# One layer stack on one core: the order of ScalarE's work in a step of the final stage

## The chip, the cores and the metric

The kernel runs on one core of a Trainium2 chip. The metric is the device time of one execution in microseconds; several executions are taken and their median is quoted. A trace of one execution, taken by the hardware profiler, gives each engine's instructions with their starts and durations.

Five engines work side by side, each through its own list of instructions in order: TensorE (PE in the rows; its weight loads are PEld), VectorE (DVE), ScalarE (ACT), GpSimd (POOL) and SyncE (SP, which issues DMAs here). They meet at semaphores: an instruction waits until a count is reached, and another raises it.

## The reference, cut to what matters

32 sequences of 64 tokens with 128 features pass four layers, each added to its input: an autocorrelation attention, a mixture of eight experts with two chosen per token, a masked cross attention, and a linear adapter. The change lies in the last two, which are one stage of the kernel:

```python
def _L1_xattn_ref(Q, K, V, pad_mask, ...):
    q = Q @ Wq + bq; k = K @ Wk + bk; v = V @ Wv + bv
    scores = jnp.einsum('bqd,bkd->bqk', q, k) * scale
    scores = jnp.where(pad_mask == 0, -1e9, scores)
    out = jnp.einsum('bqk,bkd->bqd', jax.nn.softmax(scores, axis=-1), v)
    return _layernorm(out @ Wo + bo, g0, beta0)
...
x = x + _L0_ffn_ref(_layernorm(x), ...)
x = x + _L1_xattn_ref(_layernorm(x), ctx, ctx, mask, ...)
x = x + _L1_ffn_ref(_layernorm(x), W, b, ids, weights)
```

Three deviations (reciprocal square roots of a variance) are needed per group of tokens: of x2 (the rows after the experts), of the attention's output, and of x3 (the rows after the attention).

## The kernel before, in words

The 2048 tokens are 16 tiles of 128, handled two at a time: eight groups, g = 0 to 7. The final stage is a pipeline written out by hand. In step k the engines work on several groups at once: group k is gathered from the experts and scored, group k-1 gets its softmax and its weighted values, group k-3 goes through the adapter, and group k-4 is finished. All order inside an engine is the order in which the program lists the calls; semaphores alone tie the engines together.

In a step k (3 to 6; the first steps leave out what has no group yet) the engines do, in order:

- **TensorE**: `scores(k)`: transposes of x2 (line 1163), the sum of x2 and an offset into bank 2 (1169, 1170), the centred rows (1175), the scores (1181); `turn_x3` (1190) and `offset_x3` (1197, 1198) of group k-3; `turn_p(k-1)`, the transposes of the probabilities (1206); `adapter(k-3)` (1214); `weighted(k-1)`, the weighted values (1223).
- **ScalarE**: `squared(k-2)` (791) over the weighted values of group k-2; `turned_x2(k)`, the copy of the transposed rows (799) and of the sum in bank 2 (801); `squared_x2(k)` (806); `turned_x3(k-3)` (823); `exponentials(k-1)` (830); `offset_x3(k-3)`, the copy of bank 2 (838); `turned_p(k-1)`, the copy of the transposed probabilities (844); `seeds(k)` (813, 816).
- **VectorE**: the gated rows of group k in two passes (1598), with `lack(k-1)` (1570) between the passes; four short operations that refine the seeds into deviations (1575 to 1589); `scaled_scores(k-1)` (1612); `attended(k-3)` (1623); `peak(k-1)` (1618); sums and moments of x3 (1635, 1639); `finished(k-4)` (1665); and three variances (1654, 1657, 1650), the last of which raises the semaphore for the seeds.
- **GpSimd** issues the gathers of expert rows (597) and, for the steps from 6 on, makes the deviations itself by a power (604).

The seeds are a first estimate of a deviation. One exponential of the variance's bits gives the estimate for all variances of the step at once, one square gives half of its square, and VectorE refines both. `seeds(k)` waits for the variances of step k, and `lack(k)`, which VectorE runs in step k+1, waits for the seeds. Only steps 0 to 5 have seeds (`SEEDED = 6`).

The probabilities' copy waits for TensorE's transposes, those for the exponentials; the weighted values wait for that copy. Bank 2 is shared: TensorE's sum of x2 in step k+1 waits until ScalarE has copied the offset of group k-3 out of it, and `finished(k-3)` in the next step reads that copy.

Of the kernel before, what the change touches and what calls it, by code (L numbers as in the profile page):

```python
# [48 lines left out]
SEEDED = 6  # L49
# [55 lines left out]
def build(nc, x, ctx, mask, Wq0, bq0, Wk0, bk0, Wv0, bv0, Wo0, bo0, wg, w1, b1, w2, b2,  # L105
          Wq1, bq1, Wk1, bk1, Wv1, bv1, Wo1, bo1, g0, beta0, WA, bA, ids, weights, consts, out):
    es = ExitStack()
    with es:
# [345 lines left out]
        def live_rows(k):  # L454
            return slice(0, 3 if k > 2 else 2 if k == 2 else 1)
# [166 lines left out]
        def _(act):  # L622
# [165 lines left out]
            def squared(g):  # L788
                act.wait_ge(s_pv, g + 1)
                for t in range(PER):  # L790
                    last = act.activation(square_g[:, g % 2, t, :], bank[4 + 2 * (g % 2)][:, 2 * t * D:(2 * t + 1) * D],
                                          ACT.Square, scale=float(D) ** -0.5, accum_out=squares[:, g % 2, t:t + 1])
                last.then_inc(s_squared, 1)

            def turned_x2(g):
                act.wait_ge(s_x2T, g + 1)
                if g > 0:
                    act.wait_ge(s_scr, g)
                act.activation(x2T_g[:], bank[0][:, 0:GC], ACT.Copy).then_inc(s_x2T_ev, 1)  # L799
                act.wait_ge(s_off2, g + 1)  # L800
                act.activation(tiles(x2b_all, g), pair(bank[2][:, 0:GC]), ACT.Copy).then_inc(s_x2b_ev, 1)

            def squared_x2(g):
                act.wait_ge(s_x2c, g + 1)
                for t in range(PER):
                    last = act.activation(square2_g[:, t, :], bank[0][:, GC + t * P:GC + (t + 1) * P],
                                          ACT.Square, scale=float(D) ** -0.5, accum_out=squares2[:, g % 2, t:t + 1])
                last.then_inc(s_square2, 1)

            def seeds(k):  # L810
                rows = live_rows(k)
                act.wait_ge(s_var3, k + 1)
                act.activation(near3[:, k, rows, :], ve3[:, k, rows, :].bitcast(I32), ACT.Exp,
                               bias=seed_bias, scale=SEED_SCALE).then_inc(s_near3, 1)
                act.wait_ge(s_near3, k + 1)
                act.activation(half3[:, k, rows, :], near3[:, k, rows, :], ACT.Square, scale=0.5 ** 0.5
                               ).then_inc(s_half3, 1)

            def turned_x3(g):
                act.wait_ge(s_x3T, g + 1)  # L820
                if g > 0:
                    act.wait_ge(s_ad, g)
                act.activation(x3T_g[:], bank[5][:, 0:GC], ACT.Copy).then_inc(s_x3T_ev, 1)

            def exponentials(g):
                act.wait_ge(s_scr_max, g + 1)
                if g > 0:
                    act.wait_ge(s_pT, g)
                for t in range(PER):
                    last = act.activation(p_g[:, t, :], sc_g[:, g % 2, t, :], ACT.Exp, bias=nmax[:, g % 2, t:t + 1],  # L830
                                          accum_out=psums[:, g % 2, t:t + 1])
                last.then_inc(s_p_ok, 1)

            def offset_x3(g):
                act.wait_ge(s_off3, g + 1)
                if g > 1:
                    act.wait_ge(s_fin, g - 1)
                act.activation(x3b_g[:, g % 2], pair(bank[2][:, 0:GC]), ACT.Copy).then_inc(s_x3b_ev, 1)

            def turned_p(g):  # L840
                act.wait_ge(s_pT, g + 1)
                if g > 0:
                    act.wait_ge(s_pv, g)
                act.activation(pT_g[:], bank[1][:, 0:GC], ACT.Copy).then_inc(s_pT_ev, 1)  # L844

            act.activation(warm[:, 0:1], warm[:, 1:2], ACT.Exp)
            for k in range(LAST):
                if k > 1:
                    squared(k - 2)
                turned_x2(k)  # L850
                squared_x2(k)
                if k > 2:
                    turned_x3(k - 3)
                if k > 0:
                    exponentials(k - 1)
                if k > 2:
                    offset_x3(k - 3)
                if k > 0:
                    turned_p(k - 1)
                if k < SEEDED:  # L860
                    seeds(k)

            squared(LAST - 2)
            turned_x2(LAST)
# [920 lines left out]
```

## Time and profile before

| what | value |
|---|---|
| median of 3 executions | 225.07 us (223.81 to 225.35) |
| the profiled execution's own time | 226.54 us |
| its span, first to last instruction | 224.7 us |
| busy: PE / PEld / DVE / ACT / POOL | 82% / 65% / 63% / 53% / 53% |
| matmuls in the profile | 1161 |
| mean granted TensorE clock | 0.947 of full speed |
| first transposes of the final stage | 162.36 us after the span's start |

The span is what the rows are read in: a row's start is counted from the first instruction. The time of an execution is longer, since it holds what lies ahead of and behind the instructions. A busy share is an average over the whole span; the final stage is its last part, some 62 us.

### The profile page before, as it was taken

How to read it: one execution, taken by the hardware profiler on the slowest of the kernel's cores; microseconds unless marked ns; L12 is line 12 of the kernel's file. 1: busy time of each engine (PE TensorE's matmuls, PEld its weight loads, DVE VectorE, ACT ScalarE, POOL GpSimd, SP SyncE). 2: the span in 40 equal slices, each digit the busy share in tenths (PEclk: the TensorE clock that was granted, in tenths of full speed). 3: DMA queues.
4: the chain of work that ended last, by engine and by line, in shares of the span. 5: the costliest groups of instructions: out<-in, count | busy, mean ns of one | idle time of the engine just before them, and what ended most of it. 6: DMA issues, size and time to landing. Idle time of an engine off the chain costs nothing.

```text
span 224.7 us, 4217 instructions
## 1 busy us (share of the span) xinstructions
PE 184.9 (82%) x1161; PEld 145.9 (65%) x1161; DVE 140.6 (63%) x606; ACT 119.7 (53%) x353; POOL 120.1 (53%) x134
## 2 busy tenths in 40 slices
PE   7888899998887878897999999980178798897970
PEld 2577799997886766757667866770156566565740
DVE  4776788899877894366465442260244478788771
ACT  2468889876445695442543454342044666665720
POOL 5223025445566467778778777403777777504330
PEclk9999999999999999999999999999555799999996
DMA  6949993100000001122322232211112122200011
GB/s 224 276 103 288 323 307 149 26 23 26 25 23 28 26 0 50 47 64 65 96 73 60 66 105 82 60 35 58 53 52 54 51 54 55 72 23 23 28 46 47
DMA packets 19769, 18.36 MB, mean 82 GB/s; under 512 B 2544, under 2 KB 16166, under 8 KB 19622
## 3 DMA queue, kind: packets, MB, share of 16 engines
q1 hardware_dynamic: 17370, 13.40, 19.7%
q0 software_dynamic: 2368, 4.73, 7.9%
q8 instruction: 8, 0.13, 0.3%
q14 instruction: 11, 0.09, 0.1%
q10 hardware_dynamic: 12, 0.00, 0.0%
HBM read 13.93 MB, written 4.19 MB: 81 GB/s over the span
## 4 chain that ended last, share of the span: by engine, by line
PE 48%; POOL 13%; issue 11%; DVE 10%; ACT 9%; DMA 4%; DVEq 3%; SPq 0%; POOLq 0%; ACTq 0%
PE bank L1127 11%; PE bank L1115 9%; POOL xr_g L576 5%; PE bank L886 3%; POOL y_all L597 3%; ACT p_g L830 2%; POOL h_g L566 2%; PE bank L990 2%; PE bank L1223 2%; PE bank L1175 2%; PE bank L1206 2%; PE bank L934 2%; POOL xh_g L558 1%; DMA xr_g<-expert_rows_in,row_of 1%; PE bank L1169 1%
## 5 line engine op out<-in xcount | busy, mean ns | idle before, releaser
L576 POOL DMA_INDIRECT xr_g<-expert_rows_in,row_of x32 | 37.7, 1177 | 12.2 <-issue 9.1
L597 POOL DMA_INDIRECT y_all<-expert_rows_out,from_slot x32 | 30.4, 951 | 20.6 <-DMA expert_rows_out<-y_g 11.2
L767 ACT ACTIVATE h_g<-bank,cols 128x512 f32<-128x512 f32 x32 | 21.7, 688 | 28.7 <-PE bank L1115 28.0
L1127 PE MATMUL bank<-w_all,h_g 128*128 (+1 forms) x256 | 30.1, 275 | 0.0
L1127 PEld LDWEIGHTS bank<-w_all,h_g 128*128 128x128 f32 x256 | 29.5, 192 | 0.5 <-issue 0.5
L1115 PE MATMUL bank<-xrT_g,w_g 128*128 128x512 f32 x56 | 25.2, 592 | 0.0
L552 POOL TENSOR_TENSOR rstd<-ve,cst 128x2 f32<-128x2 f32 x8 | 5.7, 714 | 27.3 <-DVE ve L1407 27.3
L1115 PEld LDWEIGHTS bank<-xrT_g,w_g 128*128 128x128 f32 x56 | 10.1, 190 | 10.0 <-issue 9.8
L1598 DVE SCALAR_TENSOR_TENSOR x_all<-y_all,gate,x_all 128x128 f32<-128x128 f32 x32 | 10.1, 348 | 10.0 <-DMA y_all<-expert_rows_out,from_slot 9.3
L1487 DVE COPY w_g<-w_all 128x512 f32<-128x512 f32 x8 | 3.5, 434 | 19.6 <-PE bank L1115 14.0
L604 POOL TENSOR_TENSOR rstd<-ve,cst 128x2 f32<-128x2 f32 (+2 forms) x7 | 6.2, 885 | 17.4 <-DVE ve L1650 8.7
L1163 PE MATMUL bank<-cst,x_all 128*128 128x128 f32 x16 | 4.1, 347 | 13.6 <-DVE x_all L1598 13.6
L558 POOL TENSOR_SCALAR xh_g<-x_all,mv,rstd 128x128 f32<-128x128 f32 x16 | 13.1, 825 | 1.3 <-DMA expert_rows_in<-xh_g 0.6
L1163 PEld LDWEIGHTS bank<-cst,x_all 128*128 128x128 f32 x16 | 2.1, 167 | 16.0 <-issue 11.7
L1557 DVE TENSOR_TENSOR y_g<-bank,b_b 128x512 f32<-128x512 f32 x8 | 5.5, 691 | 11.0 <-PE bank L1127 10.9
L1223 PE MATMUL bank<-vw_all,pT_g 128*128 128x256 f32 x32 | 10.0, 438 | 1.5 <-ACT pT_g L844 1.4
L588 POOL DMA_INDIRECT a_rows<-in_L_ffn_W,a_idx x8 | 9.0, 1125 | 2.4 <-issue 2.4
L533 POOL TENSOR_TENSOR rstd<-ve,power 128x2 f32<-128x2 f32 (+2 forms) x4 | 4.1, 1016 | 10.3 <-DVE ve L1281 10.3
L799 ACT ACTIVATE x2T_g<-bank 128x256 f32<-128x256 f32 x8 | 3.1, 384 | 11.8 <-PE bank L1163 11.8
L632 ACT ACTIVATE xh_g<-x_all,nmr,rstd 128x128 f32<-128x128 f32 x16 | 7.0, 490 | 3.6 <-DVE nmr L1286 3.6
L934 PE MATMUL bank<-cst,qk_g 128*128 128x128 f32 x32 | 7.0, 300 | 2.1 <-DVE qk_g L1375 2.1
L1223 PEld LDWEIGHTS bank<-vw_all,pT_g 128*128 128x128 f32 x32 | 5.9, 206 | 3.8 <-ACT pT_g L844 3.2
(268 smaller groups left out, 522.7 us busy)
## 6 DMA issues: line engine op xcount, KB each, us to landing
w_all<-in_L_ffn_w SPq DMA_DIRECT2D x1, 2048.0 KB, 10.4
expert_rows_out<-y_g SPq DMA_DIRECT2D x8, 256.0 KB, 2.4
mask_i<-in_mask_Bx1xS_ik SPq DMA_DIRECT2D x1, 1024.0 KB, 7.2
expert_rows_in<-xh_g SPq DMA_DIRECT2D x8, 128.0 KB, 1.8
out<-fin_g SPq DMA_DIRECT2D x8, 128.0 KB, 1.8
ctx_all<-in_ctx SPq DMA_DIRECT2D x1, 768.0 KB, 7.6
cst<-in_constants SPq DMA_DIRECT2D x1, 640.0 KB, 4.0
x_all<-in_x SPq DMA_DIRECT2D x2, 256.0 KB, 3.5
```

The lines of the kernel that those rows point to most:

```text
L558: last = pool.tensor_scalar(xh2_g[:, t, :], x1_all[:, i, :], mv2[:, i, 0:1], rstd2[:, i:i + 1], ALU.subtract, ALU.mult)
L576: pool.indirect_dma_start(out=xr_g[:, e % 2, c, :], out_offset=None, in_=xbuf, in_offset=bass.IndirectOffsetOnAxis(ap=row_of[:, e * SC + c ...
L588: pool.indirect_dma_start(out=a_rows[:, i, :], out_offset=None, in_=WA.rearrange("a o d -> (a o) d"), in_offset=bass.IndirectOffsetOnAxis( ...
L597: pool.indirect_dma_start(out=y_all[:, t, k, :], out_offset=None, in_=ybuf, in_offset=bass.IndirectOffsetOnAxis(ap=from_slot[:, k, t:t + 1 ...
L632: last = act.activation(xh_g[:, t, :], x_all[:, bass.ds(PER * j + t, 1), :].rearrange("p a d -> p (a d)"), ACT.Identity, bias=nmr1[:, bass ...
L767: act.activation(h_g[:, c, :], bank[1 + c][:, :], ACT.Gelu, bias=cols36[:, bass.ds(HC * e + c, 1)]).then_inc(s_gelu, 1)
L886: pe.matmul(bank[7][:, :].rearrange("p (a b) -> p a b", b=P), ones16[:], ones16[:].unsqueeze(1).to_broadcast([P, 4, P]), start=True, stop= ...
L934: pe.matmul(bank[3][:, t * P:(t + 1) * P], qk_g[:, t, 0, :], c1, start=True, stop=False)
L1115: pe.matmul(bank[1 + c][:, :], w1_g[:, c * P:(c + 1) * P], xrT_g[:], start=True, stop=True).then_inc(s_f1, 1)
L1127: last = pe.matmul(bank[6][:, s * D:(s + 1) * D], h_g[:, c, s * P:(s + 1) * P], w2_all[:, bass.ds(e, 1), c, :].rearrange("p a d -> p (a d) ...
L1223: last = pe.matmul(bank[4 + 2 * (g % 2)][:, 2 * t * D:2 * (t + 1) * D], pT_g[:, t * P:(t + 1) * P], vw_all[:, PER * g + t, :, :].rearrange ...
L1598: last = v.scalar_tensor_tensor(out=x1_all[:, i, :], in0=y_all[:, i, k, :], scalar=gate[:, k, i:i + 1], in1=x1_all[:, i, :], op0=ALU.mult, ...
```

## The change

In a step of the final stage ScalarE's calls behind the exponentials come in another order. Before: offset copy, copy of the turned probabilities, seeds. After: seeds, copy of the turned probabilities, offset copy. The other engines' programs and all semaphores stay as they are, and so does the part behind the loop.

```diff
                 if k > 0:
                     exponentials(k - 1)
+                if k < SEEDED:
+                    seeds(k)
+                if k > 0:
+                    turned_p(k - 1)
                 if k > 2:
                     offset_x3(k - 3)
-                if k > 0:
-                    turned_p(k - 1)
-                if k < SEEDED:
-                    seeds(k)
```

The loop runs over k = 0 to 6. In step 0 there are neither exponentials nor copies, in steps 1 and 2 no offset copy, and in step 6 no seeds.

## Rows read from the trace of the kernel before

**Rows 1.** The profile's first line.
```profile
span 224.7 us, 4217 instructions
```

**Rows 2.** ScalarE's timeline: start, us, operation, [idle before, releaser].
```profile
178.22 0.19 ACT L830 ACTIVATION_READ_ACCUMULATOR p_g<-q_g,nmax 128x1 f32 x1
...
190.31 0.19 ACT L830 ACTIVATION_READ_ACCUMULATOR p_g<-q_g,nmax 128x1 f32 x1
190.40 0.37 ACT L838 ACTIVATE x3b_g<-bank 128x256 f32<-128x256 f32 x1
191.02 0.38 ACT L844 ACTIVATE pT_g<-bank 128x256 f32<-128x256 f32 x1 [0.26 <-PE bank L1206]
191.30 0.29 ACT L813 ACTIVATE near<-ve,cst 128x6 f32<-128x6 int32 x1
...
192.63 0.28 ACT L791 ACTIVATE qk_g<-bank 128x128 f32<-128x128 f32 x1 [0.79 <-PE bank L1223]
...
193.25 0.39 ACT L799 ACTIVATE x2T_g<-bank 128x256 f32<-128x256 f32 x1
...
205.07 0.28 ACT L791 ACTIVATE qk_g<-bank 128x128 f32<-128x128 f32 x1 [1.22 <-PE bank L1223]
...
205.59 0.38 ACT L799 ACTIVATE x2T_g<-bank 128x256 f32<-128x256 f32 x1
```

**Rows 3.** Four stretches: length, busy time and count per engine, clock, DMA share, GB/s.
```profile
178.31:184.35 6.04, 5.01 (x25) 3.34 (x25) 3.94 (x22) 3.93 (x21) 4.52 (x6) 1.00 0.22 57
184.35:190.40 6.05, 5.46 (x29) 3.83 (x29) 4.51 (x22) 4.21 (x21) 4.53 (x6) 1.00 0.17 45
190.40:196.80 6.40, 5.46 (x29) 3.83 (x29) 4.93 (x25) 4.22 (x21) 3.48 (x4) 1.00 0.26 73
196.80:202.85 6.05, 5.46 (x29) 3.83 (x29) 4.93 (x25) 4.22 (x22) 0.00 (x0) 1.00 0.07 22
```

**Rows 4.** The chain that ended last, in step 4: start, us, what.
```profile
191.63 0.22 ACT half L816
191.87 0.17 DVE lack L1570
...
192.11 0.35 DVE x_all L1598
```

**Rows 5.** VectorE's waits, 160 us on: total us, times, longest.
```profile
DVE lack L1570 <- ACT half L816: 4.5, 5, 1.4
```

**Rows 6.** VectorE's timeline, columns as in rows 2.
```profile
184.21 0.16 DVE L1650 TENSOR_SCALAR ve<-squares 128x2 f32<-128x2 f32 x1
...
185.82 0.17 DVE L1570 SCALAR_TENSOR_TENSOR lack<-half,ve 128x6 f32<-128x6 f32 x1 [0.93 <-ACT half L816]
...
190.78 0.20 DVE L1650 TENSOR_SCALAR ve<-squares 128x2 f32<-128x2 f32 x1
...
194.09 0.61 DVE L1612 SCALAR_TENSOR_TENSOR q_g<-bank,rstd,penalty 128x128 f32<-128x128 f32 x2 [0.51 <-issue]
...
197.18 0.16 DVE L1650 TENSOR_SCALAR ve<-squares 128x2 f32<-128x2 f32 x1
```

**Rows 7.** TensorE's timeline, columns as in rows 2.
```profile
172.59 2.07 PE L1223 MATMUL bank<-vw_all,pT_g 128*128 128x256 f32 x4 [0.47 <-ACT pT_g L844]
...
191.46 1.13 PE L1223 MATMUL bank<-vw_all,pT_g 128*128 128x256 f32 x4
192.78 0.44 PE L1163 MATMUL bank<-cst,x_all 128*128 128x128 f32 x2 [0.19 <-DVE x_all L1598]
...
193.69 0.71 PE L1175 MATMUL bank<-cst,x2T_g 128*128 128x128 f32 x4
...
194.76 0.71 PE L1181 MATMUL bank<-kT_all,x2T_g 128*128 128x128 f32 x4 [0.35 <-DVE q_g L1612]
...
203.91 1.13 PE L1223 MATMUL bank<-vw_all,pT_g 128*128 128x256 f32 x4
204.88 0.38 PE L1163 MATMUL bank<-cst,x_all 128*128 128x128 f32 x2
```

## The prediction

> **What bounds the kernel now.** The profile's first page comes first, for the size of the thing: the span is 224.7 us [rows 1], and the edit touches only ScalarE's order in the final stage, about the last quarter. The rest is left as it was, so only that stage has to be read, and inside it only the steps in which ScalarE still makes the seeds (k = 0 to 5).
>
> I mark a step by **E**, the moment at which ScalarE can issue the instruction behind the exponentials: the start of the offset copy, 190.40 in step 4 [rows 2], and 178.31 in step 2, where no offset copy exists yet: 0.09 us behind the start of the last accumulator read, as 190.40 is behind 190.31 [rows 2]. The table of stretches cut at these marks [rows 3] shows steps of 6.04, 6.05, 6.40 and 6.05 us at a granted clock of 1.00, with no engine busy through a whole step (TensorE, the fullest, 5.46 of 6.05). So a chain of waits sets the step, not an engine.
>
> The chain of waits [rows 4] names it for step 4: behind the copy of the turned probabilities come the seeds, whose square is at 191.63, VectorE's lack (191.87), the second pass over the gated rows (192.11), and then TensorE's next step. The list of waits agrees: VectorE stood 4.5 us before lack in five steps, each time for the seeds' square [rows 5]. What matters is how much each next obstacle would still hold if the seeds came earlier. I read that from the three engines' timelines.
>
> **The change, part by part.** Nothing is added or removed: the same activations with the same operands, in another order. No DMA is issued by a moved piece, and no SP or POOL queue is passed. Two pieces move: the seeds ahead of the turned probabilities, and the offset copy behind them.
>
> *Seeds earlier.* Now the probabilities' copy is at E+0.62, the first seed at E+0.90, the square at E+1.23, and lack at E+1.47 [rows 2, 4]. In the new order the first seed stands at E if its wait for the variance is over, the square 0.33 later, its end 0.21 after that and lack 0.03 later (the same gaps as 191.30, 191.63, 191.87): E+0.57, earlier by 0.90 us. The copy behind them can issue about 0.12 us after the square does (my estimate; the accumulator reads, of like length, issue 0.09 before the next), at E+0.45. It waits for TensorE's transposes until E+0.62 anyway: the engine sat idle 0.26 us for them [rows 2]. So two seeds fit into a hole that was partly the offset copy and partly idle, and the copy keeps its place. Cost: zero, covered by those transposes; without that cover it would be 0.45 us a step.
>
> *Is the variance there?* A seed waits for VectorE's last variance of the step. In the trace it ends at 184.37 in step 3 (E+0.02), 190.98 in step 4 (E+0.58) and 197.34 in step 5 (E+0.54) [rows 6], with E from the bounds of the stretches [rows 3]. Taken as they stand, steps 4 and 5 would stall. But VectorE's whole step hangs on lack: from lack at 185.82 to the end of the variance at 190.98 are 5.16 us [rows 6]. In step 2 the seed can go at once (TensorE, and not VectorE, was late there), so lack comes 0.90 earlier, the variance of step 3 about 0.9 earlier, and so on. The loop variance to seed to lack to variance is 0.03 + 0.57 + 5.16 = 5.76 us, shorter than a step. So in the new order the variance of step k+1 is ready at E+0.57+5.16 = E+5.73, before the next E so long as a step takes more than that. I take the stall at zero.
>
> The Trainium skill, page "TensorE: Matmul & The Clock Gate" (section on the engine queue depths), calls ScalarE's queue a strict FIFO: nothing behind a waiting seed could pass it. The rows agree so far as ScalarE's starts follow the program's order; none shows a seed that held a ready copy. By that rule and the old variance times, the change would lose time in steps 4 and 5, and the sum would be that of rival D.
>
> *Offset copy later.* It goes from E to E+0.90, right behind the probabilities' copy (a 256-column copy issues 0.28 before its successor: 191.02 to 191.30 [rows 2]), and ends at about E+1.27. Waiting for it are TensorE's sum of the next step into the same bank, which comes behind transposes that start at E+2.38 now, and VectorE's finished rows a step later. Cost: zero, hidden behind the weighted values on TensorE (E+1.06 on [rows 7]).
>
> *What is late next.* Lack 0.90 earlier puts the gated rows at about E+1.42. That does not become the gain:
> - TensorE is in order. The weighted values start at E+1.06 (191.46) and the next step's first transposes could start 0.97 later, as 203.91 to 204.88 shows where no rows were waited for [rows 7]: E+2.03 against E+2.38 now (192.78). This floor leaves 0.35 us.
> - ScalarE squares the attended rows behind the weighted values, at E+2.23 (192.63), and is free for the turned x2 copy 0.52 later, as 205.07 to 205.59 shows [rows 2]: E+2.75. That copy starts at E+2.85 now (193.25 [rows 2]), and TensorE goes on with the centred rows 0.44 later (193.69 [rows 7]). This floor leaves only **0.10 us**.
>
> So of 0.90 us freed, 0.10 reaches the end of a step; the rest turns into idle time of VectorE and of the transposed rows. The new limit is the loop exponentials, turned probabilities, weighted values, squares, x2 copy, centred rows, scores, x3, exponentials: 5.95 us, above VectorE's 5.76.
>
> *One extra in step 5.* It took 6.40 and not 6.05. VectorE stood 0.51 us ahead of the scaled scores at 194.09, with "issue" as its reason [rows 6], and TensorE's scores, at 194.76, were late by 0.35 for it [rows 7]. Should this stand return at the same instruction, VectorE now reaches it 0.90 earlier in its step, ends the scaled scores at about E+3.4 (lack at E+0.57, 2.22 from lack to their start, 0.61 long), and TensorE's scores want the bank only 0.72 behind the centred rows (194.76 less 0.35, from 193.69), at E+3.9. So 0.35 us is hidden.
>
> *Where it counts.* Step 0 has no exponentials, so its order stays. In step 1 the early seed meets weighted values that take 2.07 us there, from 172.59 [rows 7], and TensorE's next step already follows them without a wait for rows. I put both at zero. From E of step 2 to E of step 6 there are four steps: 4 x 0.10 + 0.35 = **0.75 us**. The tail behind them starts from weighted values again (its first square, 205.07, is E+2.22 of step 6), so it moves along whole.
>
> **The sum.** The profiled execution took 226.54 us with a span of 224.7; 1.84 lie around the span, which the change doesn't touch. Less 0.75 it would be 225.79, with a span of 223.95. The median of the three timed runs is lower, 225.07; the difference is taken off that: **224.3 us**, 0.3% less.
>
> **Bounds.** The copy's issue behind the square (0.12) was not seen in this order; from 0.09 to a full 0.21 it stays below E+0.62. The gain of a step has 0 as lower end (if the 0.52 us of the squares is longer beside a transposition than in the tail) and 0.35 as upper (TensorE's floor), though VectorE's 5.76 us loop caps it at 0.29. The 0.35 of step 5 is lost if VectorE's stand falls elsewhere.
>
> **Rivals.**
> A, above: 224.3.
> B: the x2 copy isn't bound by the squares, and VectorE's loop sets the step: 4 x 0.29 = 1.2 us, 223.9. For it speaks that the 0.52 us was read in the tail; against it that 192.63 and 193.25 leave no more than 0.10.
> C: the chain of waits is taken at its word and all 0.90 us of four steps vanish: 3.6 us, 221.5. Against it stand VectorE's 5.76 us loop and TensorE's order; for it only that the seeds are on the chain.
> D, slower: the seed's wait blocks the probabilities. It decides from a variance later than E+0.17 (0.62 less 0.45). With the trace's E+0.58 the first seed starts at E+0.61, the copy at E+1.06 in place of 0.62, and weighted values, squares and x2 copy follow 0.44 later, less the 0.10 of slack: 0.34 us a step. In steps 4 and 5 that is 0.7 us: 225.8. Against it: the loop of 5.76 us, which brings the variance ahead of E from step 3 on.
> E: nothing reaches the end (squares and transposes bind as now, step 5's stand returns): 225.1.
>
> **How the numbers follow.** A 0.60, B 0.12, C 0.04, D 0.12, E 0.12. The likeliest gives 224.3. The range holds A, B, D and E, with the runs' own spread (223.81 to 225.35, so A from the fastest run is about 223.0): 222.9 to 225.8; C and what scatter is left stay out. A measurement of this kernel tells about 1% from no change, 222.8 to 227.3 here. Only C, and B on a fast base, goes below: 0.06. Above it would take three times D: 0.03. Within: 0.91.
>
> **What would show it.** Right: the seed directly behind the exponentials in steps 2 to 5 with no wait for VectorE; the copy of turned probabilities still 0.62 behind E; lack no longer waiting for the square by more than a few tenths; TensorE's first transposes directly behind the weighted values; steps of 5.95 us. Wrong: an idle time of ScalarE before the seed (D), or steps near 5.75 (B) or 6.05 (E).

## The result, and the profile after

Over 20 executions each, the changed kernel takes 223.18 us at the median (220.78 to 224.57) and the kernel before 225.24 (223.28 to 226.54). The ratio is 0.9913 with a 95% interval of 0.9885 to 0.994: 0.9% less, which is 1.3 to 2.6 us. The time lies inside the predicted range, on its lower side, and the gain is more than twice the 0.75 us of the sum.

The profiled execution has a span of 221.6 us, 3.1 less than before. Not all of that is the change's: the kernel before was traced in the slowest of its 20 executions (226.54 us). So the steps come first. These are the stretches from E of step 2 to E of step 6 after the change, with the columns of [rows 3]: length, busy time and count of PE, PEld, DVE, ACT and POOL, granted clock, DMA share, GB/s.

```profile
176.74:182.39 5.65, 4.57 (x25) 3.32 (x25) 4.46 (x23) 3.73 (x20) 4.43 (x5) 1.00 0.23 57
182.39:188.03 5.64, 5.02 (x29) 3.81 (x29) 4.40 (x24) 4.00 (x21) 4.12 (x6) 1.00 0.19 48
188.03:193.68 5.65, 5.02 (x29) 3.81 (x29) 4.60 (x22) 4.10 (x21) 4.43 (x5) 1.00 0.30 83
193.68:199.73 6.05, 5.02 (x29) 3.81 (x29) 5.17 (x26) 3.99 (x21) 0.94 (x1) 1.00 0.15 43
```

Against 6.04, 6.05, 6.40 and 6.05 [rows 3] three steps are shorter by 0.39, 0.41 and 0.75 us, and the fourth not at all: 1.55 us together, at the same granted clock.

The other 1.5 us of the span lie ahead of E of step 2, and nearly all of them are the clock's: step 1 took 1.82 us less, and it began 0.25 us later. Step 1, from its E to that of step 2, reads so in the two traces (before, then after):

```profile
171.27:178.31 7.04, 5.54 (x19) 4.11 (x19) 3.56 (x16) 3.44 (x19) 5.52 (x6) 0.60 0.22 56
```

```profile
171.52:176.74 5.22, 3.49 (x19) 2.50 (x19) 3.42 (x16) 3.33 (x20) 4.00 (x5) 1.00 0.20 55
```

TensorE's granted clock was 0.50 (1.2 GHz) through the start of the final stage in both, from its first transposes at 162 us on. In the changed kernel's execution it was back at 2.4 GHz before 171.52, ahead of the first instruction that the change moves (a seed, at 171.52); in the other it came back at about 177. Another execution of the kernel before, further down, has the early rise and a step 1 of 5.32 us; so 1.72 of the 1.82 us are the clock's and 0.10 the order's.

VectorE's wait for the seeds, 4.5 us in five steps before [rows 5], is now 1.4 us in three:

```profile
DVE lack L1570 <- ACT half L816: 1.4, 3, 0.5
```

ScalarE around E of step 4, 188.03, which answers to [rows 2]: the two instructions of the seeds, the copy of the turned probabilities, the offset copy, the square of the weighted values and the x2 copy.

```profile
188.12 0.30 ACT L813 ACTIVATE near<-ve,cst 128x6 f32<-128x6 int32 x1
188.45 0.21 ACT L816 ACTIVATE half<-near 128x6 f32<-128x6 f32 x1
188.66 0.38 ACT L844 ACTIVATE pT_g<-bank 128x256 f32<-128x256 f32 x1
188.94 0.38 ACT L838 ACTIVATE x3b_g<-bank 128x256 f32<-128x256 f32 x1
190.26 0.28 ACT L791 ACTIVATE qk_g<-bank 128x128 f32<-128x128 f32 x1 [0.94 <-PE bank L1223]
...
190.78 0.38 ACT L799 ACTIVATE x2T_g<-bank 128x256 f32<-128x256 f32 x1
```

The probabilities' copy is at E+0.63, where it was; the x2 copy is at E+2.75, 0.52 behind the square, as forecast. TensorE in the step before that (E = 182.39), which answers to [rows 7]:

```profile
183.45 1.13 PE L1223 MATMUL bank<-vw_all,pT_g 128*128 128x256 f32 x4
184.42 0.38 PE L1163 MATMUL bank<-cst,x_all 128*128 128x128 f32 x2
...
185.57 0.71 PE L1175 MATMUL bank<-cst,x2T_g 128*128 128x128 f32 x4 [0.23 <-ACT x2T_g L799]
186.12 0.61 PE L1181 MATMUL bank<-kT_all,x2T_g 128*128 128x128 f32 x4
186.57 0.38 PE L1190 MATMUL bank<-cst,x_all 128*128 128x128 f32 x2
```

The transposes stand 0.97 behind the weighted values and the centred rows at E+3.18: both floors of the prediction are met. But from the centred rows to the next E there are now 2.46 us (185.57 to 188.03). In step 4 before, the same stretch was 2.76 (187.64 to 190.40). These rows of the kernel before show where the 0.30 were:

```profile
187.64 0.71 PE L1175 MATMUL bank<-cst,x2T_g 128*128 128x128 f32 x4
188.36 0.71 PE L1181 MATMUL bank<-kT_all,x2T_g 128*128 128x128 f32 x4
188.91 0.41 PE L1190 MATMUL bank<-cst,x_all 128*128 128x128 f32 x2
```

The scores (1181) started 0.72 behind the centred rows and not 0.55, and the x3 transposes (1190) 0.55 behind the scores and not 0.45: 0.27 of the 0.30. No idle time stands in either row, since the matmuls before were still ending. The waits of TensorE's weight loads (178 to 204 us, kernel before) name the releaser of the scores; after the change the row is gone.

```profile
PEld bank L1181 <- DVE q_g L1612: 1.1, 4, 0.5
```

In all four steps the scores waited until VectorE had read the scores before them out of bank 7, and VectorE hung on the seeds.

### The profile page after: what moved, and what is told of

The parts are those of the page before. It is cut to its first block, busy times and chain, and to the rows that moved or that the text cites. A ratio compares the mean times of both kernels' runs of the same rounds, so it can differ in the third digit from the quotient of the medians.

```text
span 221.6 us, 4217 instructions
## 1 busy us (share of the span) xinstructions
PE 180.9 (82%) x1161; PEld 144.3 (65%) x1161; DVE 141.0 (64%) x606; ACT 118.7 (54%) x353; POOL 120.0 (54%) x134
## 4 chain that ended last, share of the span: by engine, by line
PE 46%; POOL 13%; issue 11%; DVE 10%; ACT 10%; DMA 5%; DVEq 3%; SPq 0%; POOLq 0%; ACTq 0%
PE bank L1127 11%; PE bank L1115 9%; POOL xr_g L576 5%; PE bank L1223 3%; PE bank L886 3%; POOL y_all L597 3%; POOL h_g L566 2%; ACT p_g L830 2%; PE bank L990 2%; PE bank L1175 2%; DMA xr_g<-expert_rows_in,row_of 2%; PE bank L934 2%; POOL xh_g L558 2%; ACT qk_g L791 1%; PE bank L1092 1%
## 5 line engine op out<-in xcount | busy, mean ns | idle before, releaser
L1223 PE MATMUL bank<-vw_all,pT_g 128*128 128x256 f32 x32 | 9.0, 404 | 1.9 <-ACT pT_g L844 1.9
L886 PE MATMUL bank<-ones 128*128 128x512 bf16 x19 | 6.8, 543 | 1.4 <-POOL ones L520 1.4
```

The source lines that it names most:

```text
L886: pe.matmul(bank[7][:, :].rearrange("p (a b) -> p a b", b=P), ones16[:], ones16[:].unsqueeze(1).to_broadcast([P, 4, P]), start=True, stop= ...
L1223: last = pe.matmul(bank[4 + 2 * (g % 2)][:, 2 * t * D:2 * (t + 1) * D], pT_g[:, t * P:(t + 1) * P], vw_all[:, PER * g + t, :, :].rearrange ...
```

## The experiments

Marks are read as in the prediction: E is the moment behind the exponentials. Each ratio compares 10 to 12 executions with executions of the kernel before from the same set; the medians of that kernel alone lie between 224.44 and 225.30 us in the four sets. Where so little is at stake, the steps in the trace decide.

**The two moves apart.** First the seeds alone. Against the changed kernel only the offset copy goes back ahead of the probabilities' copy:

```diff
-                if k > 0:
-                    turned_p(k - 1)
                 if k > 2:
                     offset_x3(k - 3)
+                if k > 0:
+                    turned_p(k - 1)
```

> The seeds are moved directly behind the exponentials, the offset copy stays ahead of the turned probabilities. Theory (seeds carry the whole gain; a step is then 5.65 us by weighted values, squares, x2 copy, centred rows, scores): the probabilities' copy starts at E+0.72 in place of E+0.62, so steps 3 to 5 take about 5.75 us; 0.3 us more than the changed kernel, about 223.5. Rival (the later offset copy carries a share of the gain of its own): steps near 6.05, about 225.

Measured: ratio to before 0.995 (0.9896 to 1.0003). Steps, from E of step 3 to E of step 6:

```profile
183.76:189.47 5.71, 5.02 (x29) 3.81 (x29) 4.45 (x23) 3.90 (x21) 4.19 (x6) 1.00 0.17 47
189.47:195.20 5.73, 5.02 (x29) 3.81 (x29) 4.59 (x21) 3.91 (x21) 4.51 (x5) 1.00 0.30 82
195.20:201.28 6.08, 5.02 (x29) 3.81 (x29) 5.28 (x28) 4.00 (x22) 0.00 (x0) 1.00 0.12 32
```

The probabilities' copy stood at E+0.70 to 0.71 in steps 3 and 4, and the steps are 0.07, 0.08 and 0.03 us longer than the changed kernel's, 0.18 together where 0.3 was expected. The seeds carry nearly all of the gain; the later offset copy keeps the probabilities' copy in its place.

Then, in the kernel before, the offset copy alone goes behind the probabilities' copy, with the seeds last as before.

> Only the offset copy is moved, behind the turned probabilities; the seeds stay last. Theory (TensorE's scores wait until VectorE has read the scores before them out of bank 7, and VectorE hangs on the seeds): the seeds come 0.28 us later than in the kernel before, and each of the steps from 3 to 6 takes 6.33 in place of 6.05 us, three steps in all: 0.8 us slower than before, about 226. Rival (squares and x2 copy set the step): the 0.10 us between them is used up by the later lack only through TensorE's transposes, also 6.33; so this run tells only whether the offset copy gains by itself (then 225.2 or less).

Measured: ratio 1.0045 (0.9997 to 1.0093). The three steps that have both an offset copy and seeds:

```profile
183.16:189.48 6.32, 5.46 (x29) 3.83 (x29) 4.51 (x23) 4.21 (x21) 4.80 (x6) 1.00 0.20 53
189.48:196.20 6.72, 5.46 (x29) 3.83 (x29) 5.05 (x25) 4.22 (x21) 2.87 (x4) 1.00 0.22 60
196.20:202.52 6.32, 5.46 (x29) 3.83 (x29) 4.93 (x25) 4.22 (x21) 0.00 (x0) 1.00 0.07 21
```

The first seed came 0.27 us later (E+1.17 for 0.90) and each step took 0.27 to 0.32 us more. A step in the old order follows the seeds one for one; by itself the offset's move costs time.

**The wait that the prediction missed.** In the kernel before, the scores of odd groups go to the free half of bank 1, so that TensorE need not wait for VectorE's last reading:

```diff
+        def score_columns(g):
+            return bank[1][:, GC:2 * GC] if g % 2 and g < LAST else bank[7][:, 0:GC]
...
-                if g > 0:
+                if g == LAST:
                     pe.wait_ge(s_scr_read, g)
+                elif g > 1:
+                    pe.wait_ge(s_scr_read, g - 1)
```

VectorE's scaled scores read the same columns, and for odd groups wait for the probabilities' copy to have left bank 1.

> The kernel before, with the scores of odd groups in the free half of bank 1, so that TensorE's scores no longer wait until VectorE has read bank 7. Theory (that wait was the one the prediction missed): steps of about 5.75 us in place of 6.05, scores 0.55 behind the centred rows in place of 0.72, together 1.2 to 1.5 us faster than before, about 223.9. Rival (the order seeds, lack, gated rows, transposes set the step, and the scores were late for TensorE's own reasons): 6.05 us, 225.2.

Measured: ratio 1.0006 (0.9955 to 1.0057), steps of 6.03, 6.08, 6.43 and 6.08 us. The theory in this form fell. The scores did start 0.55 behind the centred rows, but the x3 transposes right behind them then waited, and started 0.72 behind the scores:

```profile
186.16 0.71 PE L1178 MATMUL bank<-cst,x2T_g 128*128 128x128 f32 x4
186.71 0.61 PE L1186 MATMUL bank<-kT_all,x2T_g 128*128 128x128 f32 x4
187.43 0.44 PE L1195 MATMUL bank<-cst,x_all 128*128 128x128 f32 x2
```

```profile
PEld bank L1195 <- DVE x_all L1630: 1.5, 4, 0.6
```

(Lines are shifted here: 1195 is the x3 transposes, 1630 the attended rows.) VectorE computes the attended rows directly behind the scaled scores. Two waits on the same run of VectorE lay behind each other, and taking one away bared the second.

In the changed kernel the same edit was expected to do nothing.

> The changed kernel, with the scores of odd groups in the free half of bank 1. Theory (in the new order bank 7 is read in time): no difference to the changed kernel, steps of 5.65, 5.65, 5.65 and 6.05 us, about 223.2. Rival (bank 7 still sets a part): shorter than 5.65.

Measured: ratio 0.9968 (0.9927 to 1.0009); steps of 5.64, 5.64 and 6.01 us from E of step 3 on. Bank 7 no longer counts there.

So both waits were taken away from the kernel before: the two banks of scores stay, and VectorE's attended rows go ahead of its scaled scores.

```diff
                     deviation(k - 1)
                     v.drain()
-                    scaled_scores(k - 1)
                 if k > 2:
                     attended(k - 3)
+                if k > 0:
+                    scaled_scores(k - 1)
```

> The kernel before with the two banks of scores, and with VectorE's attended rows put ahead of its scaled scores. Theory (in the kernel before VectorE's run behind the seeds is the bound twice over: TensorE's scores wait for the scaled scores, and the x3 transposes right behind them wait for the attended rows; with two banks only the second was left and the step stayed at 6.05): with both gone TensorE runs on, and a step takes about 5.78 us, the x3 transposes right behind the scores. Rival (the gated rows behind lack and the transposes of x2 set the step): 6.05 us again.

Measured: ratio 0.9949 (0.9903 to 0.9996). The steps, with ScalarE's order untouched:

```profile
176.48:182.25 5.77, 4.72 (x25) 3.24 (x25) 3.79 (x19) 3.94 (x20) 4.25 (x6) 1.00 0.21 54
182.25:188.02 5.77, 5.17 (x29) 3.73 (x29) 4.53 (x23) 4.22 (x21) 4.55 (x5) 1.00 0.21 58
188.02:194.08 6.06, 5.24 (x29) 3.79 (x29) 4.94 (x25) 4.32 (x21) 4.54 (x6) 1.00 0.27 76
194.08:199.84 5.76, 5.20 (x29) 3.76 (x29) 4.96 (x25) 4.22 (x22) 0.34 (x1) 1.00 0.13 36
```

Three steps are 5.76 to 5.77 against the 5.78 expected. The third, 6.06, holds VectorE's stand, here 0.41 us; the exponentials waited for it by way of the peak. This settles it: the kernel before was held by VectorE's run from lack to the attended rows, and about 0.3 us of each step lay in it. The 0.12 us from 5.77 to the changed kernel's 5.65 are about the 0.10 that the prediction had.

**The step that gained nothing.** After the change the stretch from E of step 5 to E of step 6 is still 6.05 us. The timelines of VectorE (with the last variances of steps 3, 4 and 5, line 1650) and of ScalarE around E = 193.68:

```profile
181.73 0.16 DVE L1650 TENSOR_SCALAR ve<-squares 128x2 f32<-128x2 f32 x1
...
187.93 0.15 DVE L1650 TENSOR_SCALAR ve<-squares 128x2 f32<-128x2 f32 x1
...
190.95 0.61 DVE L1612 SCALAR_TENSOR_TENSOR q_g<-bank,rstd,penalty 128x128 f32<-128x128 f32 x2 [0.50 <-issue]
...
194.10 0.15 DVE L1650 TENSOR_SCALAR ve<-squares 128x2 f32<-128x2 f32 x1
```

```profile
194.29 0.30 ACT L813 ACTIVATE near<-ve,cst 128x6 f32<-128x6 int32 x1 [0.51 <-DVE ve L1650]
194.62 0.21 ACT L816 ACTIVATE half<-near 128x6 f32<-128x6 f32 x1
194.73 0.36 ACT L844 ACTIVATE pT_g<-bank 128x256 f32<-128x256 f32 x1
```

The last variance ended 0.50 ahead of E in step 3, 0.05 behind it in step 4 and 0.57 behind it in step 5. Step 4 is the first with finished rows in VectorE, and in step 5 its stand of half a microsecond came back at the same instruction (0.35 more than the 0.15 of the other steps). The seed waited, and the copy behind it went to E+1.05. To test this, VectorE's finished rows were put behind the variances, which should then end 0.67 us sooner:

```diff
-                if k > 3:
-                    finished(k - 4)
                 v.drain()
                 ...
                 variance_x2(k).then_inc(s_var3, 1)
+                if k > 3:
+                    finished(k - 4)
```

> The changed kernel with VectorE's finished rows put behind the three variances, so that the seeds' wait is over 0.67 us earlier. Theory (the changed kernel's step 5 takes 6.05 because the variance ends 0.57 behind the exponentials and the seed holds up the probabilities' copy): steps of 5.65 from 2 to 6 at full clock, the seed of step 5 at E+0.0, 0.40 us less than the changed kernel, about 222.8. Rival (step 5 is long for VectorE's stand of 0.5 us ahead of the scaled scores, wherever the variance is): 6.05 again.

Measured: ratio 0.996 (0.9925 to 0.9994), not to be told from the changed kernel by the times. In the trace the stand is still there (0.51 us), the seed starts at E+0.10 (E+0.0 was expected), the copy at E+0.63, and the last two steps are:

```profile
186.62:192.26 5.64, 5.02 (x29) 3.82 (x29) 4.60 (x24) 3.99 (x21) 4.42 (x5) 1.00 0.31 83
192.26:197.91 5.65, 5.05 (x29) 3.84 (x29) 4.96 (x27) 4.11 (x21) 1.29 (x3) 1.00 0.17 46
```

The 0.40 us are found. They were lost to the seed's wait for the variance.

**The clock.** Both kernels were traced once more.

> The kernel before once more, for the clock. Theory (when TensorE's clock rises in the final stage differs from one execution to the next and has nothing to do with the order): step 1 takes 7.0 or 5.3 us, as the clock rises at about 176 or 171; the later steps 6.05, 6.05, 6.40, 6.05. Rival (the old order holds the clock down): the rise at about 176.

> The changed kernel once more, for the clock. Theory (chance): the rise at 171 or at 176, and a second fall at about 178 in some executions; later steps 5.65, 5.65, 6.05 at full clock. Rival (the new order lifts the clock early): the rise at 171 again, and none at 176.

Measured: 225.32 and 224.39 us, one execution each. The kernel before had the early rise this time: step 1 took 5.32 us at full clock, the next four 6.03, 6.06, 6.47 and 6.05. So the early rise does not need the change: one kernel has it in one execution and not in another. Compared at the same clock, E of step 2 to E of step 6 is 24.61 us before and 22.99 after, 1.62 less, and step 1 is 0.10 shorter. The changed kernel this time had a second fall behind step 1:

```profile
171.48:176.70 5.22, 3.49 (x19) 2.50 (x19) 3.32 (x16) 3.33 (x19) 4.00 (x5) 1.00 0.20 56
176.70:183.42 6.72, 5.87 (x25) 4.35 (x25) 4.59 (x23) 3.83 (x20) 5.20 (x6) 0.75 0.22 57
```

The step took 6.72 in place of 5.65 us: a fall costs 1.1 us, over half the gain. The runs with the seeds alone, with two banks after the change and with the variances first had it too; none of the five traces with the old order did (in two of them, though, the clock had only just risen, at about 176 us). The difference was sought in step 1, through which TensorE is 0.10 us sooner.

> The changed kernel with the old order in step 1 alone. Theory (the second fall of TensorE's clock at about 177, seen in four of five traces with the new order and in none of five with the old, comes from step 1, where TensorE's next step is through 0.10 us earlier and stands idle longer before 177): no fall in this trace, step 1 of 5.32 us, then 6.0, 5.65, 5.65 and 6.05; about 0.2 us slower where the clock holds, 1.1 us faster than the executions with the fall. Rival (chance, or another part of the order): a step of 6.8 us behind step 1 again.

> The kernel before with the new order in step 1 alone. Theory (step 1 brings the fall): step 1 of 5.22 us, and a fall of the clock at about 177 with a step of 7 us or more in some executions; without a fall 6.05, 6.05, 6.40, 6.05 behind it, 0.1 us faster than before. Rival (chance): as the kernel before, no fall.

> The changed kernel with the variances ahead of the finished rows and with the old order in step 1. Theory: steps of 5.32, 6.0, 5.65, 5.65 and 5.65 us without a fall of the clock; the best of the kernels tried, about 222.5. Rival (the fall is chance): a step of 6.8 us in the trace, about 223.0 as with the variances first alone.

The edit is one condition: `seeds(1)` stands last in the first and third, and it alone stands early in the second. Measured: ratios 0.9909 (0.9864 to 0.9953), 1.0001 (0.9958 to 1.0043) and 0.99 (0.9866 to 0.9935); the first and the third can't be told by them from the changed kernel's 0.9913. The first had no fall (5.31, 5.65, 5.65, 5.65, 5.97; the 6.0 expected for its second step was a slip, since the seeds of step 1 act on step 1). The second had one behind step 1. The third had one too, inside step 1, against its expectation. The second's steps 1 and 2, then the third's step 1:

```profile
169.70:174.92 5.22, 3.57 (x19) 2.42 (x19) 3.32 (x15) 3.38 (x19) 4.00 (x5) 1.00 0.23 59
174.92:181.70 6.78, 5.94 (x25) 4.41 (x25) 4.77 (x23) 3.83 (x20) 5.10 (x6) 0.75 0.22 54
```

```profile
171.20:177.42 6.22, 4.95 (x19) 3.60 (x19) 3.49 (x16) 3.55 (x19) 4.70 (x6) 0.73 0.19 53
```

With the new order in step 1 five of six traces have a second fall, with the old order one of seven. That is a lean and no proof, and the old order is not safe from it. The timed executions don't settle it: their mean granted clock, by kernel, is 0.950 to 0.956 with the new order in step 1 and 0.952 to 0.957 with the old. Whether the order brings the fall stays open.

## Why the prediction was right, and where its size was wrong

- *The hole for the seeds*: right. With the variance there, the copy of the probabilities stayed at E+0.62 to 0.63, and lack came at E+0.56 in steps 2 and 3 (0.57 forecast).
- *The offset copy at no cost*: right, and it is needed: without it the probabilities' copy stood at E+0.70 to 0.71.
- *The two floors*: right to a hundredth: transposes 0.97 behind the weighted values, x2 copy at E+2.75, centred rows at E+3.18.
- *"This floor leaves only 0.10 us"*: here the sum failed. It took the 2.76 us from the centred rows to the next E as fixed. They held 0.30 us of waiting for VectorE, which hangs on lack, and lack came 0.90 earlier. A step gained 0.10 + 0.30 = 0.40. A sign of it stood in the chain of waits that the prediction read: behind the second pass at 192.11 that chain does not go to TensorE's transposes, as the prediction says, but on in VectorE, to the scaled scores and only then to TensorE's scores. (In the step before, without the stand, it does go by the transposes.)

```profile
192.72 0.08 DVE nearer L1575
...
194.09 0.35 DVE q_g L1612
...
194.76 0.71 PE bank L1181 x4
```

- *Rival B*: it named a gain of 0.29 a step, for another reason: that the x2 copy was not bound. It was. Its 1.2 us left out the 0.35 of step 5; with it the sum would have been 1.5, near the measured one for the wrong reason.
- *The extra 0.35 in step 5*: right that it is hidden at the scores (6.40 to 5.65 is 0.40 + 0.35), wrong that it ends there.
- *The stall at zero*: right up to step 3 and nearly in step 4 (0.09 us). The loop of 5.76 us was compared with a step of 5.95; the step became 5.65, so VectorE's loop was the longer one, and it was counted without the stand of step 5. Nor did the loop cap a step's gain at 0.29, as the bounds had it: it makes the variance later by only about 0.1 us a step, and by rival D's own sum up to 0.17 behind E costs nothing. In step 4 it was 0.05 behind; in step 5, with the stand, 0.57. There rival D happened, once: a copy 0.43 later and 0.40 us not gained. The transposes for that copy ended at 194.27, and it started at 194.73 behind the seed. The Trainium skill, page "TensorE: Matmul & The Clock Gate" (on the engine queue depths), calls ScalarE's queue a strict FIFO, and this trace agrees.
- *The whole*: 0.75 us forecast; 1.55 to 1.72 by the traces at an equal clock; 1.3 to 2.6 by the times. What the times show beyond the steps is inside their interval. The two errors ran against each other: 0.75, and 4 x 0.30 that were missed, less the 0.40 lost behind step 5, make 1.55. By the prediction's own signs a step of 5.65 us speaks against it: it wanted 5.95, and 5.75 already stood for B. That the time lies in the range is in part luck: the lower end came from the fastest run of the kernel before, and not from a shorter step.

## What to carry to other kernels

Before you call the stretch behind a floor fixed, look inside it for waits of the same late engine: a weight load's wait or a gap between two starts shows them where the matmul's row has no idle time. Taking one of them away may bring nothing, since a second can lie right behind it; what helps both is the work on which both hang. An instruction moved forward takes its wait along, so compare its producer's loop with the step as it will be, and not as it is.

## What the runs showed of the hardware

- TensorE's clock in the final stage rose to 2.4 GHz at about 166, 171 or 176 us of the span (granted clock 0.50, then 1.00) in executions of the same or nearly the same program; step 1 of the kernel before then took 7.04 or 5.32 us. That is as large as the whole gain of the change.
- A stand of 0.50 to 0.51 us ahead of VectorE's scaled scores of step 5, put down to "issue", was there before, after and with the variances first. With the attended rows put ahead of them it came ahead of the attended rows (0.41 us), so in that run it went with the place in VectorE's program. Its cause was not tried.
